# A fused linear-attention and mixture-of-experts kernel: one slot tile's load moved to ScalarE, and the order of work changed around the start and the end of the expert products

### What does this kernel compute?

```python
def reference(x, wq, bq, wk, bk, wv, bv, wo, bo, Wr, W1, b1, W2, b2):   # x: (4, 512, 128) f32
    x = x + attention(layernorm(x))      # 16 heads of 8
    x = x + moe(layernorm(x))            # 8 experts, F = 512

def attention(x):                        # fm(t) = elu(t) + 1
    q, k, v = fm(x @ wq + bq), fm(x @ wk + bk), x @ wv + bv     # split into heads
    kv = einsum('bnhd,bnhe->bhde', k, v)
    z = 1 / (einsum('bnhd,bhd->bnh', q, k.sum(axis=1)) + 1e-6)
    return einsum('bnhd,bhde,bnh->bnhe', q, kv, z).reshape(B, N, D) @ wo + bo

def moe(x):                              # top-1 routing
    probs = softmax(x @ Wr)
    e, p_max = argmax(probs), max(probs)
    return p_max * (gelu(x @ W1[e] + b1[e]) @ W2[e] + b2[e])    # exact gelu
```

### What does the change do?

The load of slot tile 1 is issued by ScalarE instead of SyncE, from a register read of its own. The last batch's probability steps on VectorE stand ahead of the rank steps that wait for TensorE. On TensorE the first W1 product stands ahead of the last rank sums, four of the five late groups of warming matmuls use 256 columns instead of 512 (three of them twice as many matmuls, one as many, now between the transposes of tiles 0 and 1), and the last W1 product is done in two halves, with the W2 product of the tile before between them. The last and the first W2 product wait for each quarter of GELU's result by itself.

```diff
--- before.py
+++ after.py
@@ -30,7 +30,7 @@
 LN_EPS = 1e-5
 DEN_EPS = 1e-6
 WARM_START = (8, 3)
-WARM_LAST = (2, 9, 2, 11, 4)
+WARM_LAST = (2, 18, 4, 22, 4)
 
 
 def preln_linear_attention_moe(nc, x, wcat, bias, W1, b1, W2, b2, out):
@@ -336,6 +336,8 @@
                 sp.wait_ge(rows_out[b][0], 16 * J)
             for i in range(EARLY):
                 rows_there(B - 2, AHEAD, i)
+                if i == 1:
+                    continue
                 sp.dma_start(slot[:, i, :], rows_dram[bass.ds(at[i], P), :]).then_inc(slot_in[i], 16)
 
 
@@ -591,6 +593,11 @@
             act.preload_act_table(ACT.Gelu)
             copy_scT(B - 1)
             act.wait_ge(early_expert, 1)
+            at = tile_values(mybir.EngineType.Activation, start_a, (E + 1) * REGION - P, slice(1, 2))
+            for b in range(B - 2):
+                act.wait_ge(rows_out[b][0], 16 * J)
+            act.wait_ge(rows_out[B - 2][0], 16 * AHEAD[0])
+            act.dma_start(slot[:, 1, :], rows_dram[bass.ds(at[0], P), :]).then_inc(slot_in[1], 16)
             expert = list(tile_values(mybir.EngineType.Activation, expert_a, E - 1, slice(0, W1_ACT)))
             act.wait_ge(w1_in, 32)
             for i in range(W1_ACT):
@@ -817,23 +824,23 @@
             def last_slots_and_probability():
                 b = B - 1
                 ts = tiles(b)
+                shifts(b)
+                dve.wait_ge(ex_s, b)
+                dve.tensor_scalar(ex[:, ts, :], ex[:, ts, :], -1.0, 1.0, ALU.mult, ALU.add).then_inc(exp_ch, 1)
+                dve.wait_ge(exp_ch, 1)
+                dve.reciprocal(ex[:, ts, :], ex[:, ts, :]).then_inc(exp_ch, 1)
                 dve.wait_ge(rk_mm, B)
                 dve.tensor_tensor(rk_m[:, ts, :], rk_ps[b].rearrange("p (j e) -> p j e", j=J),
                                   onehot[:, ts, :], ALU.mult).then_inc(rkm_s, 1)
-                dve.wait_ge(ex_s, b)
-                dve.tensor_scalar(ex[:, ts, :], ex[:, ts, :], -1.0, 1.0, ALU.mult, ALU.add).then_inc(exp_ch, 1)
+                dve.wait_ge(exp_ch, 2)
+                dve.tensor_scalar(ex[:, ts, :], ex[:, ts, :], 2.0, -1.0, ALU.mult, ALU.add).then_inc(exp_ch, 1)
                 dve.wait_ge(rkm_s, B)
                 dve.tensor_reduce(rank[:, ts], rk_m[:, ts, :], AX_X, ALU.add).then_inc(rank_s, 1)
-                dve.wait_ge(exp_ch, 1)
-                dve.reciprocal(ex[:, ts, :], ex[:, ts, :]).then_inc(exp_ch, 1)
+                dve.wait_ge(exp_ch, 3)
+                dve.tensor_reduce(exsum[:, ts], ex[:, ts, :], AX_X, ALU.add).then_inc(exsum_s, 1)
                 dve.wait_ge(rank_s, B)
                 dve.scalar_tensor_tensor(out=slot_at[:, ts], in0=first[:, ts], scalar=float(REGION), in1=rank[:, ts],
                                          op0=ALU.mult, op1=ALU.add).then_inc(slot_at_s, 1)
-                dve.wait_ge(exp_ch, 2)
-                dve.tensor_scalar(ex[:, ts, :], ex[:, ts, :], 2.0, -1.0, ALU.mult, ALU.add).then_inc(exp_ch, 1)
-                shifts(b)
-                dve.wait_ge(exp_ch, 3)
-                dve.tensor_reduce(exsum[:, ts], ex[:, ts, :], AX_X, ALU.add).then_inc(exsum_s, 1)
                 dve.wait_ge(exsum_s, J + b)
                 dve.reciprocal(rows[:, ts, PROB], exsum[:, ts]).then_inc(prob_s, 1)
 
@@ -1241,9 +1248,9 @@
                                      start=False, stop=j == J - 1)
                 return last
 
-            def keep_warm(n, dst):
+            def keep_warm(n, dst, cols=BANK):
                 for _ in range(n):
-                    pe.matmul(dst, ones_bf[:, 0:P], ones_bf[:], start=True, stop=True)
+                    pe.matmul(dst[:, 0:cols], ones_bf[:, 0:P], ones_bf[:, 0:cols], start=True, stop=True)
 
             pe.wait_ge(ones_bf_s, 1)
             keep_warm(WARM_START[0], warm_ps)
@@ -1284,13 +1291,13 @@
             keep_warm(WARM_LAST[0], warm2_ps)
             rank_sums(B - 2)
             product_nd(B - 1)
-            keep_warm(WARM_LAST[1], warm2_ps)
+            keep_warm(WARM_LAST[1], warm2_ps, BANK // 2)
             scores_T(B - 1)
-            keep_warm(WARM_LAST[2], warm2_ps)
+            keep_warm(WARM_LAST[2], warm2_ps, BANK // 2)
             product_o(B - 1)
             pe.wait_ge(early_expert, 1)
             expert = list(tile_values(mybir.EngineType.PE, expert_a, E - 1))
-            keep_warm(WARM_LAST[3], warm2_ps)
+            keep_warm(WARM_LAST[3], warm2_ps, BANK // 2)
 
             def slots_T(i):
                 if i >= 2:
@@ -1300,25 +1307,27 @@
                 else:
                     pe.wait_ge(h_s, i - HB_ACT + 1)
                 pe.transpose(tT_ps[i % 2][:, 0:P], hb[:, i % H_RING, :], ident[:]).then_inc(tT_mm, 1)
-            def hidden(i):
-                pe.wait_ge(tT_s, i + 1)
-                if i == 0:
-                    pe.wait_ge(x1_s, B)
-                    pe.wait_ge(lg_s, B)
-                by_act = len([t for t in W1_BY_ACT if t <= i])
-                if i in W1_BY_ACT:
-                    pe.wait_ge(w1a_s, by_act)
-                else:
-                    pe.wait_ge(w1_s, i + 1 - by_act)
-                if i >= 2:
-                    pe.wait_ge(hid_s, (i - 1) * FC)
-                for c in range(FC):
+            def hidden(i, cs=range(FC)):
+                if cs[0] == 0:
+                    pe.wait_ge(tT_s, i + 1)
+                    if i == 0:
+                        pe.wait_ge(x1_s, B)
+                        pe.wait_ge(lg_s, B)
+                    by_act = len([t for t in W1_BY_ACT if t <= i])
+                    if i in W1_BY_ACT:
+                        pe.wait_ge(w1a_s, by_act)
+                    else:
+                        pe.wait_ge(w1_s, i + 1 - by_act)
+                    if i >= 2:
+                        pe.wait_ge(hid_s, (i - 1) * FC)
+                for c in cs:
                     dst = hid2_ps if i in ALONE and c >= FC // 2 else hid_ps[i % 2]
                     last = pe.matmul(dst[:, c * P:(c + 1) * P], w1_st[:, i % W1_RING, c * P:(c + 1) * P],
                                      tT[:, i % RING, :], start=True, stop=True)
                     if i in ALONE and c == FC // 2 - 1:
                         last.then_inc(half_mm, 1)
-                last.then_inc(hid_mm, 1)
+                if cs[-1] == FC - 1:
+                    last.then_inc(hid_mm, 1)
 
             def down(i):
                 if i == 0:
@@ -1328,22 +1337,27 @@
                 if i >= 2:
                     pe.wait_ge(y_s, i - 1)
                 for c in range(FC):
-                    if i in ALONE and c % (FC // 2) == 0:
-                        pe.wait_ge(hid_s, i * FC + c + FC // 2)
+                    if i in ALONE:
+                        pe.wait_ge(hid_s, i * FC + c + 1)
                     last = pe.matmul(y_ps[i % 2][:, 0:D], hid[:, i % 2, c, :],
                                      w2_sb[c][:].rearrange("p e d -> p (e d)")[:, bass.ds(expert[i] * D, D)],
                                      start=c == 0, stop=c == FC - 1)
                 last.then_inc(y_mm, 1)
 
             slots_T(0)
+            keep_warm(WARM_LAST[4], warm2_ps, BANK // 2)
             slots_T(1)
-            keep_warm(WARM_LAST[4], warm2_ps)
+            hidden(0)
             rank_sums(B - 1)
-            hidden(0)
             for i in range(SLOT_TILES):
                 rows_late = i + 2 in (2, EARLY, EARLY + 1, EARLY + MIDDLE)
                 if i + 2 < SLOT_TILES and not rows_late:
                     slots_T(i + 2)
+                if i + 1 == SLOT_TILES - 1:
+                    hidden(i + 1, range(FC // 2))
+                    down(i)
+                    hidden(i + 1, range(FC // 2, FC))
+                    continue
                 if i + 1 < SLOT_TILES:
                     hidden(i + 1)
                 if i + 2 == EARLY:
```

### What did one profiled run look like?

One profiled execution on the slowest core, in us unless ns is written; L12 is line 12 of the kernel. 1 busy time (PEld: TensorE's weight loads), 2 busy tenths in 40 slices (PEclk: granted clock), 3 DMA queues, 4 the chain that ended last, 5 costly groups with the idle time before them and its releaser, 6 DMA issues.

```text
span 98.7 us, 2562 instructions
## 1 busy us (share of the span) xinstructions
PE 88.7 (90%) x700; PEld 76.9 (78%) x700; DVE 70.4 (71%) x322; ACT 57.3 (58%) x179; POOL 57.4 (58%) x100
## 2 busy tenths in 40 slices
PE   3989999999989879999899999999999999999700
PEld 1248978978977768564499999999999999999600
DVE  5789975479779897967899959777577568644400
ACT  3253886656812624628467789766775875776300
POOL 6554828924086758776427507777766645754640
PEclk9999999999999999999999999999999999999997
DMA  2999999994000011114021224654411000010000
GB/s 36 349 286 354 395 307 290 296 300 104 0 27 27 27 55 37 55 51 120 24 55 60 81 60 111 159 146 116 121 48 45 16 11 17 20 33 23 0 0 0
DMA packets 12125, 10.52 MB, mean 107 GB/s; under 512 B 1472, under 2 KB 9920, under 8 KB 12112
## 3 DMA queue, kind: packets, MB, share of 16 engines
q1 hardware_dynamic: 10576, 7.82, 29.0%
q0 software_dynamic: 1248, 2.14, 6.6%
q10 hardware_dynamic: 288, 0.40, 1.1%
HBM read 7.68 MB, written 3.13 MB: 110 GB/s over the span
## 4 chain that ended last, share of the span: by engine, by line
PE 69%; DVE 13%; issue 4%; ACT 3%; DMA 2%; POOLq 2%; POOL 1%; SPq 1%; ACTq 0%
PE psum L1317 21%; PE psum L1333 20%; PE psum L1119 4%; PE psum L1161 4%; DVE sc L730 3%; PE psum L1196 3%; PE psum L1302 3%; DMA slot<-routed_rows 2%; DVE zed L726 2%; PE psum L1178 2%; PE psum L1187 2%; PE psum L1139 2%; POOLq L83 2%; PE psum L1246 1%; POOL rs L394 1%
## 5 line engine op out<-in xcount | busy, mean ns | idle before, releaser
L425 POOL DMA_INDIRECT out_dram<-slot x23 | 23.7, 1029 | 15.5 <-DVE slot L993 9.6
L615 ACT ACTIVATE hid<-psum,b_sb 128x128 f32<-128x128 f32 x92 | 26.4, 369 | 10.0 <-PE psum L1317 10.0
L1333 PE MATMUL psum<-w_sb,hid 128*128 x184 | 24.4, 276 | 0.0
L1317 PE MATMUL psum<-tT,w_st 128*128 128x128 f32 x184 | 24.2, 275 | 0.0
L1333 PEld LDWEIGHTS psum<-w_sb,hid 128*128 128x128 f32 x184 | 22.3, 192 | 0.2
L1317 PEld LDWEIGHTS psum<-tT,w_st 128*128 128x128 f32 x184 | 22.3, 192 | 0.0
L417 POOL DMA_INDIRECT routed_rows<-rows,slot_at x16 | 16.0, 1000 | 10.5 <-issue 3.4
L993 DVE SCALAR_TENSOR_TENSOR slot<-psum,slot 128x128 f32<-128x128 f32 x23 | 8.0, 349 | 9.4 <-PE psum L1333 9.2
L1246 PE MATMUL psum<-ones_bf 128*128 128x512 bf16 x39 | 11.3, 431 | 1.5 <-DVE ones_bf L648 1.5
L957 DVE COPY w_st<-w_sb 128x512 f32 x17 | 7.3, 434 | 3.1 <-PE psum L1317 1.8
L1246 PEld LDWEIGHTS psum<-ones_bf 128*128 128x128 bf16 x39 | 4.1, 109 | 5.7 <-issue 1.8
(11 more groups left out here) (203 smaller groups left out, 151.9 us busy)
## 6 DMA issues: line engine op xcount, KB each, us to landing
w_sb<-in_W_dram SPq DMA_DIRECT2D x2, 1024.0 KB, 8.6
w_sb<-in_W_dram SPq DMA_DIRECT2D x4, 512.0 KB, 10.0
slot<-routed_rows SPq DMA_DIRECT2D x23, 66.0 KB, 2.0
x_sb<-in_x_dram SPq DMA_DIRECT2D x3, 256.0 KB, 4.4
routed_rows<-pad_rows SPq DMA_DIRECT2D x1, 528.0 KB, 6.9
b_sb<-in_b_dram SPq DMA_DIRECT2D x1, 512.0 KB, 7.4
out_dram<-slot POOLq DMA_INDIRECT x23
w_sb<-in_wcat_dram ACTq DMA_DIRECT2D x1, 264.5 KB, 3.6
```

Of the source, the lines that this page charges most:

```text
L425: pool.indirect_dma_start(out=out_flat, out_offset=bass.IndirectOffsetOnAxis(ap=slot[:, i, NUMBER:NUMBER + 1].bitcast(U32), axis=0), in_=s ...
L615: act.activation(hid[:, i % 2, c, :], src[:, c * P:(c + 1) * P], ACT.Gelu, bias=b1_sb[:, bass.ds(expert[i] * FC + c, 1)]).then_inc(hid_s, 1)
L1317: last = pe.matmul(dst[:, c * P:(c + 1) * P], w1_st[:, i % W1_RING, c * P:(c + 1) * P], tT[:, i % RING, :], start=True, stop=True)
L1333: last = pe.matmul(y_ps[i % 2][:, 0:D], hid[:, i % 2, c, :], w2_sb[c][:].rearrange("p e d -> p (e d)")[:, bass.ds(expert[i] * D, D)], star ...
```

### What were the times without the change?

| | |
|---|---|
| median of 3 runs | 101.49 us (101.3 to 102.08) |
| profiled execution, its own time | 100.45 us |
| profiled execution, span of the trace | 98.7 us |
| mean granted TensorE clock | 0.994 |
| PE busy | 88.7 us (90%) |
| DVE busy | 70.4 us (71%) |
| ACT busy | 57.3 us (58%) |
| POOL busy | 57.4 us (58%) |

### What was predicted before the run?

Bound first by a chain over several engines, then by TensorE from about 49.2 us. Up to the sixth tile likeliest 0, end -0.2 us, narrower warming nothing: 101.3 us, range 100.5 to 102.1.

### Did it help?

The edit cost 0.68% of the run time.

The changed kernel took 102.29 us (median of 42 runs, 101.26 to 103.03), the kernel before 101.41 us (42 runs, 100.64 to 102.08): ratio 1.0068, 95% interval 1.0048 to 1.0088. The ratio leaves out the changed kernel's five slowest runs (102.78 us and more), so it is nearer to 1 than the medians, which give 1.0087. The change made the kernel 0.7% slower; 101.3 us had been forecast.

A forecast was written before the change was run, and what follows sets the result against it.

The forecast's parts named there:

- Narrower warming "should change nothing": Late warming matmuls on TensorE: made narrower with nearly the same columns, they should change nothing in the time.
- The last W1 product in halves: Kernel's end: the W2 product of the tile before finishes 0.45 us earlier, last output rows slip some 0.2; counted -0.2 us.
- ScalarE's added read: Ahead of ScalarE's W1 copies: second table read and load issue take 1.0 us; copies end near 47.5 instead of 46.54.
- the forecast 51.4: Last batch's scatter: starts near 51.4 instead of 51.19, as earlier probability work gives back about 0.5 of 0.7 us.
- The way to a slower kernel that the prediction named: ScalarE's added work takes 1.6 us or more, rank sums slip 1.3, sixth tile 0.8 late: 102.6 us; slower chance 0.13.
- The new order is worth nothing: Up to the sixth slot tile: TensorE's stream, possibly 0.9 us earlier, mostly waits there; sum -0.3 to +0.2 us, likeliest 0.
- the 0.3 us of slack: At the sixth slot tile, transposed at 56.93: TensorE has only some 0.3 us to spare.

### Why was the prediction wrong?

**The main cause.** The kernel became slower because the narrower warming nearly doubles the matmuls of the four late warming groups (26 to 48), which moves a fetch of TensorE's instructions into a load that the slot tiles wait for, and because the last W1 product in halves lets TensorE wait. Each alone turns a gain of the new order into no gain, both together into a loss. With the warming put back to 512 columns the changed kernel fell from 1.0068 to 0.9995 of the kernel before; with the last W1 product in one piece, to 0.9997; with both, to 0.9925 (0.9897 to 0.9952).

**Narrower warming "should change nothing": this step failed.** The prediction put this term at nothing because the columns stay nearly the same. It did not count instructions: there are 22 matmuls more, each with a weight load. They bring a fetch of 16 KB of TensorE's instructions forward from 53.75 to 49.75 us, into the load of slot tile 3, which then takes 3.2 us instead of 1.7. Of the packets of this load and the next, one sixteenth start only behind the fetch. VectorE waits for the load 1.05 us with the counts of the late tiles behind it, and the sixth slot tile, on which TensorE waits in turn, is transposed at 58.01 us; with wide warming it was 56.95 to 57.08 in three kernels. Adding 24 short matmuls at the very start of a kernel with wide late warming moved the fetch and the load in the same way and cost 1.1 us (101.55 to 102.66 us), though the load is also issued 0.3 us later there (49.1 instead of 48.8). So the cause is shown, by taking the matmuls away and by adding them elsewhere; the size, 0.7 to 0.9% of the kernel, is less sure. The Trainium skill, "Runtime: NRT & Kernel Launch", section "Instruction fetch mechanics", says that instructions are refilled in blocks of 16 KiB through a DMA queue of the engine's own, and that the cost is mostly hidden. The packet seen is of that size (16 GB/s over 1 us). TensorE itself shows no gap at the fetch (its products start at 50.11 and 51.19 as usual), but for the load beside it the cost is not hidden here. The same skill, "DMA: Bandwidth & Descriptors", section "Queues, rings and completion order", says that a DMA engine takes a whole packet from one queue before it turns to another; a 1.1 us packet on one of 16 engines, with 18 of 288 packets left until it is over, agrees with it.

**The last W1 product in halves, forecast at -0.2 us: this term failed in sign.** It measured +0.41 us in the trace (4.30 us from the last W1 product to the last scatter instead of 3.89), and 0.49 us between the medians with wide warming (101.55 and 101.06 us). The W2 product of the tile before was to finish 0.45 us earlier; its output rows came 0.11 us earlier (1.88 us behind the start of the last W1 product instead of 1.99). The prediction let the last output rows slip by 0.2 us. It left out that the W2 product of the tile before needs its own GELU, which the full W1 product used to cover, and that the second half's GELU can only start behind it, at 94.18, for matmuls that wait until 94.68. The last output rows slipped by 0.79 us (3.67 us behind the start of the last W1 product instead of 2.88).

**ScalarE's added read, taken at 1.0 us: about right.** Its idle time ahead of the W1 copies grew from 1.61 to 2.46 us, by 0.85. The last scatter group started at 51.69 instead of the forecast 51.4, but 0.2 us stand in this trace before any of the change acts: a scatter of an earlier batch starts at 40.43 instead of 40.20. The way to a slower kernel that the prediction named, an added read of 1.6 us or more, did not come about.

**The new order is worth nothing, since TensorE waits at the sixth slot tile: half right.** TensorE does wait there in seven of eight traces. The eighth, the 100.45 us execution of the kernel before, is where the 0.3 us of slack and the whole timetable were read: its fetch happened to miss both the load and the scatter. A usual execution of that kernel (101.74 us) has the fetch at 52.50 us, in the last batch's scatter, which lands after 3.88 us, and the sixth slot tile transposed at 57.88. Beside that one the changed kernel (58.01) is only 0.13 us late at this tile, and 0.53 us at the end: the late load takes away about what the rest of the change gives, and the halves add their 0.41 us.

The timing shows that the rest does give something. With the order alone changed the kernel took 100.73 us against 101.67, ratio 0.9892 (0.983 to 0.9953), where order and load together had been forecast within 0.3 us of the kernel before. How the order gains is open. In the two traces the scatter starts at the same 51.45 us, and it lands after 3.22 instead of 3.88 us with a fetch of 0.9 us instead of 1.5; that difference may be chance. The kernel with the order alone also has two warming matmuls fewer, and their part was not separated.

The measured sum, in ratios: order and load -0.75%, halves +0.7%, narrow warming +0.7%, in all +0.7%. The intervals are 0.2 to 0.4% to either side, and by traces and medians the halves are nearer to +0.4 or +0.5%.

### What carries over to other kernels?

Count instructions, not only columns, when filler work is cut finer: on a chain of small loads the fetch of the next instructions is one more transfer, and where it lands is worth 1% here. When a kernel's times spread by 1%, or fall into two groups, compare traces of several executions before building a timetable on one; and before splitting a product at the end, check whose GELU the unsplit product was hiding.

### What did the runs show of the hardware?

One instruction fetch of 16 KB held a DMA engine for 0.9 to 1.5 us and made a 66 KB load take 3.2 to 3.3 us instead of 1.7 to 1.9, or an indirect scatter 3.0 to 3.9 us instead of 2.4 to 2.5. In the load one sixteenth of the packets, in the scatter one of 16, started only when the fetch was over. The same kernel can have the fetch at different times from one execution to the next: at 53.75 and 52.50 us in the two traces of before.
